# TensorE's order inside a half step of a streamed scan: contraction ahead of the second slot's mix products, dt rows ahead of the first slot's

## The chip, the cores and the metric

The kernel runs on one core of one Trainium2 chip. The metric is the device time of one execution in microseconds (us). TensorE (PE), VectorE (DVE), ScalarE (ACT) and GpSimd (POOL) run their own instruction streams and meet at semaphores; SyncE (SP) issues nearly all DMAs.

## What is computed

A two-layer model over 8 sequences of 512 steps, 256 wide. Layer 0 is a selective state-space block (inner width 512, state 128) and a gated MLP; layer 1 is an attention-like block with running sums and a mixture of 8 experts. The part that matters here is the recurrence of layer 0:

```python
def step(h, inp):
    u_t, dt_t, B_t, C_t = inp
    dA = jnp.exp(dt_t[:, :, None] * A_mean)
    dB = dt_t[:, :, None] * B_t[:, None, :]
    h = dA * h + dB * u_t[:, :, None]
    y_t = jnp.einsum('bds,bs->bd', h, C_t)
    return (h, y_t)
```

and the dense work that is folded in beside it, "mix": the output projection of layer 0, its MLP (`silu(x W1) * (x W2)`, then two 1024 x 1024 layers with exact gelu, then W3), and the attention block of layer 1.

## The kernel before

Three phases follow each other: a projection phase (to about 317 us), the stream phase (317 to 4312 us) and the expert phase. The change is in the stream phase, `stream_phase`.

**Tiling.** The state lies in SBUF with the 128 state channels on the partitions and 8 sequences x 512 inner channels along the free axis. Time goes in 8 chunks of 64 steps. A step is two half steps of four sequences, a half step two slots of two sequences: 128 half steps (`k`) and 256 slots (`n = 2k, 2k+1`) per chunk. The inner channels are split: in each slot POOL multiplies 384 of 512 channels by their decay (`decay_state`, L1612), and per half step DVE multiplies the other 128 (`keep`, L1640). Then DVE adds the outer product (`add`, L1650). The decay factors come from ACT: `exp_dve` (L1269) on a PSUM bank that PE filled with the dt rows (`e_rows`, L884, 3 rows of the array), and `exp_pool` (L1264) on a ring of four buffers filled by DMA. PE makes the outer products (`x_outer`, L870, two matmuls of 9 rows each) into two pairs of PSUM banks, and reads the new state back with C (`contract`, L896).

**Mix.** In chunk c PE, ACT and DVE also work on the dense layers of chunk c-1 (and the attention of c-2). Hand-written tables say in which slot PE makes which product. All products share one PSUM bank (`M0`), so each waits until ACT or DVE has emptied it of the one before. Most tables hold even slots: the 8 gate products (L970) are at 44, 48, ... 72; the up products (L980) at 46, 50, 54, 58, 63, 66, 71, 74; each of the 16 hidden outputs (L994 and L1008) is made in four shares, in four slots, 12 outputs of them in even slots and 4 in odd ones. After the last share ACT does a gelu (L1342, L1348) with a table load before and after it. There are 7 chunks with mix (the first of them without attention).

**Orders.** Each engine runs its list in order. PE in slot n waits for `add` of slot n (`h_ok`), then makes the outer product of slot n+2. In an even slot it also makes the dt rows of half step k+3, after waiting for `keep` of k+1 (`dve_kept`). ACT in half step k first empties the products of slots 2k-1 and 2k (`out_of_bank`), then does `exp_dve` and `exp_pool` of k+3. DVE does `add(2k)`, `keep(k+1)`, its mix of slot 2k, `add(2k+1)`, its mix of slot 2k+1. POOL's `decay_state` of slot n waits for `exp_pool`, for `add(n-4)` and for the contraction four half steps back.

The rows of the array differ by slot: for even n `x_outer` takes partitions 0 to 8 and 32 to 40, for odd n 64 to 72 and 96 to 104; `e_rows` takes 0 to 2 or 32 to 34:

```python
q = 32 * (g % 2 * PAIR + b)    # x_outer, g = n % 4
q = 32 * hf                    # e_rows
```

Of the kernel before, what the change touches and what calls it, by code (L numbers as in the profile page):

```python
# [69 lines left out]
def hold(eng, passed):  # L70

    eng.sem_inc(passed, 1)
# [486 lines left out]
def share(slots, n, count):  # L559

    at, per = slots.index(n), count // len(slots)
    return range(at * per, (at + 1) * per)
# [24 lines left out]
def stream_phase(nc, bank, d, used):  # L587
# [9 lines left out]
    with ExitStack() as ctx:  # L597
# [255 lines left out]
        def _(pe):  # L853
# [33 lines left out]
            def contract(c, k):  # L887

                t, hf = k // HALVES, k % HALVES
                if t % YBLK == 0 and hf == 0:  # L890
                    pe.wait_ge(y_cp, c * YBLKS + t // YBLK + 1)
                if t % DIAG == 0:
                    pe.wait_ge(diag_ok, (c * (CHUNK // DIAG) + t // DIAG) * 2 + hf + 1)
                at = t % YBLK
                for q in range(LANES):
                    mm = pe.matmul(bank[q * 32:(q + 1) * 32, Y0], cdiag[:, hf * LANES + q, at * BLK:(at + 1) * BLK],  # L896
                                   h[:, t % 2, hf * LANES + q], start=(at == 0 and hf == 0),
                                   stop=(at == YBLK - 1 and hf == 1))
                mm.then_inc(read_ok, 1)
# [6 lines left out]
            def bank_read(m, product, i, attn):  # L906

                at = ORDER.index((product, i)) - 1
                while not attn and ORDER[at][0] in OF_ATTENTION:
                    at -= 1  # L910
                before, j = ORDER[at]
                name, per, place_in = freed_by(before, j)
                pass_ = m - 1 if before in OF_ATTENTION else m
                if at < 0:
                    pass_ = pass_ - 1
                pe.wait_ge(S(name), pass_ * per + (FIRST + place_in + 1))

            def z(m, i, tail):
                if i == 0:
                    loaded(m, "wz")  # L920
                    pe.wait_ge(S("xT_in"), 16 * (m + 1))
                    if tail:
                        pe.wait_ge(h_ok, GROUPS + CHUNKS * SLOTS)
                        pe.wait_ge(S("x2_ok"), FIRST + m * 2)
                slot, _ = place(m, "wz")
                for k in range(KD):
                    mm = pe.matmul(bank[:, i if tail else M0], cT1[:, k, i * P:(i + 1) * P],
                                   w[:, slot, k * INNER:(k + 1) * INNER], start=(k == 0), stop=(k == KD - 1))
                mm.then_inc(S("z_ps"), 1)
# [96 lines left out]
            def turn_attended(m, k, tail):  # L1026
                if k == 0:
                    pe.wait_ge(S("xr_ok"), FIRST + (m + 1) * TT)
                    if tail:
                        pe.wait_ge(e_ok, CHUNKS * HALF_STEPS)  # L1030
                        pe.wait_ge(dve_kept, CHUNKS * HALF_STEPS)
                        pe.wait_ge(S("at_add"), FIRST + m * 2)
                for i in range(TT):
                    mm = pe.transpose(bank[:, 4 + k if tail else M0, i * P:(i + 1) * P],
                                      xn2[:, i, k * P:(k + 1) * P], k_["ident"][:])
                mm.then_inc(S("xn_ps"), 1)

            def q_and_k(m, i, tail):
                if i == 0:
                    loaded(m + 1, "qk")  # L1040
                    pe.wait_ge(S("xn_ok"), FIRST + (m + 1) * KD)
                elif i >= 2 and tail:
                    pe.wait_ge(S("qk_cp"), FIRST + m * TT + i - 1)
                slot, _ = place(m + 1, "qk")
                for k in range(KD):
                    mm = pe.matmul(bank[:, 4 + i % 2 if tail else M0], cT2[:, k, i * P:(i + 1) * P],
                                   w[:, slot, k * 2 * DIM:(k + 1) * 2 * DIM], start=(k == 0), stop=(k == KD - 1))
                mm.then_inc(S("qk_ps"), 1)
# [59 lines left out]
            def mix(m, n, attn):  # L1108
                if n in Z_AT:
                    bank_read(m, "z", Z_AT.index(n), attn)  # L1110
                    z(m, Z_AT.index(n), False)
                if attn and n in XN_AT:
                    bank_read(m, "xn", XN_AT.index(n), attn)
                    turn_attended(m - 1, XN_AT.index(n), False)
                if attn and n in QK_AT:
                    bank_read(m, "qk", QK_AT.index(n), attn)
                    q_and_k(m - 1, QK_AT.index(n), False)
                if n in GT_AT:
                    bank_read(m, "gT", GT_AT.index(n), attn)
                    turn_gated(m, GT_AT.index(n), False)  # L1120
                for pair in range(2):
                    if n == O_AT[pair][0]:
                        bank_read(m, "o", pair, attn)
                    if n in O_AT[pair]:
                        project(m, pair, O_AT[pair].index(n), False)
                if attn and n in KT_AT:
                    bank_read(m, "kT", KT_AT.index(n), attn)
                    turn_k(m - 1, KT_AT.index(n), False)
                if attn and n in QT_AT:
                    bank_read(m, "qT", QT_AT.index(n), attn)  # L1130
                    turn_q(m - 1, QT_AT.index(n), False)
                if attn and n in V_AT:
                    bank_read(m, "v", V_AT.index(n), attn)
                    values(m - 1, V_AT.index(n), False)
                if n in XT_AT:
                    bank_read(m, "xt", XT_AT.index(n), attn)
                    turn_normed(m, XT_AT.index(n), False)
                if n in GATE_AT:
                    bank_read(m, "gate", GATE_AT.index(n), attn)
                    gate(m, GATE_AT.index(n), False)  # L1140
                if n in UP_AT:
                    bank_read(m, "up", UP_AT.index(n), attn)
                    up(m, UP_AT.index(n), False)
                if attn and n in SWI_AT:
                    bank_read(m, "swi", SWI_AT.index(n), attn)
                    swiglu(m - 1, SWI_AT.index(n), False)
                if attn and n in OUT_AT:
                    bank_read(m, "out", OUT_AT.index(n), attn)
                    attended(m - 1, OUT_AT.index(n), False)
                for j in range(KH):  # L1150
                    if n == H1_AT[j][0]:
                        bank_read(m, "h1", j, attn)
                    if n in H1_AT[j]:
                        hidden_1(m, j, share(H1_AT[j], n, KH), False)
                    if n == H2_AT[j][0]:
                        bank_read(m, "h2", j, attn)
                    if n in H2_AT[j]:
                        hidden_2(m, j, share(H2_AT[j], n, KH), False)
                for pair in range(2):
                    if n == W3_AT[pair][0]:  # L1160
                        bank_read(m, "w3", pair, attn)
                    if n in W3_AT[pair]:
                        at = W3_AT[pair].index(n)
                        mlp_out(m, pair, at // 4, range(at % 4 * 2, at % 4 * 2 + 2), False)

            def body(c, m, last):
                for k in range(HALF_STEPS):
                    for n in (2 * k, 2 * k + 1):
                        pe.wait_ge(h_ok, c * SLOTS + n + 1 + GROUPS)
                        hold(pe, pe_passed)  # L1170
                        if not (last and n + 2 >= SLOTS):
                            x_outer(c + (n + 2) // SLOTS, (n + 2) % SLOTS)
                        if m is not None:
                            mix(m, n, not (isinstance(m, int) and m == 0))
                        if n % 2 == 0 and not (last and k + 3 >= HALF_STEPS):
                            pe.wait_ge(dve_kept, c * HALF_STEPS + k + 2)
                            hold(pe, pe_passed)
                            e_rows(c + (k + 3) // HALF_STEPS, (k + 3) % HALF_STEPS)
                    contract(c, k)

            e_rows(0, 0)
            e_rows(0, 1)
# [8 lines left out]
            for c in range(2, CHUNKS - 1):  # L1191
                body(c, c - 1, False)
# [1379 lines left out]
```

## Time and profile before

| | |
|---|---|
| time, median of 2 runs | 5389.93 us (5382.38 to 5397.47) |
| the profiled execution | 5389.25 us, span 5387.5 us |
| stream phase, first to last decay | 316.9 to 4308.6 us |
| first chunk (no mix) | 456.2 us |
| the seven chunks with mix | 493.9, 508.8, 505.7, 514.6, 505.1, 506.1, 501.2 us |
| busy share of the span | PE 88%, POOL 74%, DVE 72%, ACT 63% |

The chunk times are the distances between the starts of the decays of slot 0. A busy PE is not PE at its peak. The engine whose own idle time adds to the span is the one to look at; in the stream phase the table's first chunk gives the pace of POOL alone.

### The profile page before, as it was taken

Reading aid. Unit: us, or ns where it says so; the run is one execution under the profiler, and the core shown is the slowest. Engines: PE = TensorE matmul, PEld = TensorE weight load, DVE = VectorE, ACT = ScalarE, POOL = GpSimd, SP = SyncE. Lnnn points to the kernel's source line nnn. Section 1 sums busy time; section 2 is a strip of 40 time slices with the busy share of each in tenths; the row PEclk is TensorE's granted clock in tenths of the full one; section 3 lists DMA queues with packets and bytes.
Section 4 is the critical chain, followed back from the end, with each engine's and each line's share of the span. In section 5 each row is a group of like instructions: output and inputs, shape, how many; then the busy total and the mean of one; then the engine's idle time right before and its main releaser. Section 6 shows DMA issues by size and latency. Waiting matters only on the chain. (4 is left out here: it accounts for less than half of the span.)

```text
span 5387.5 us, 69474 instructions
## 1 busy us (share of the span) xinstructions
PE 4718.6 (88%) x21278; PEld 1827.4 (34%) x21278; DVE 3855.4 (72%) x4448; ACT 3391.4 (63%) x4022; POOL 4011.9 (74%) x2364
## 2 busy tenths in 40 slices
PE   8669998998999899989988998999899978569998
PEld 4301112223222222322222222222322334458886
DVE  6868888888988898879889987898898830500012
ACT  6646666777777877787777777777877643111112
POOL 0079998998999899989989998999899900243332
PEclk9855558998999999999999998999999989589999
DMA  3367766776777677767776776777677712245445
GB/s 112 123 212 262 246 239 227 272 263 235 253 249 271 237 256 254 270 220 251 261 263 232 264 261 243 247 261 266 242 252 265 257 51 63 77 166 179 176 176 184
DMA packets 316759, 1189.59 MB, mean 221 GB/s; under 512 B 77296, under 2 KB 115056, under 8 KB 305392
## 3 DMA queue, kind: packets, MB, share of 16 engines
q1 hardware_dynamic: 293456, 1070.18, 57.3%
q0 software_dynamic: 22944, 114.98, 6.1%
q8 instruction: 182, 2.98, 0.2%
q14 instruction: 177, 1.45, 0.1%
HBM read 1129.61 MB, written 89.19 MB: 226 GB/s over the span
## 5 line engine op out<-in xcount | busy, mean ns | idle before, releaser
L1612 POOL TENSOR_TENSOR s_h<-s_decay,s_h 128x768 f32<-128x768 f32 x2048 | 3708.8, 1852 | 282.8 <-ACT s_decay L1264 272.9
L1650 DVE TENSOR_TENSOR s_h<-s_h,bank 128x1024 f32<-128x1024 f32 x2048 | 2470.2, 1216 | 394.2 <-POOL s_h L1612 210.9
L1264 ACT ACTIVATE s_decay<-s_decay,s_a_neg 128x1536 f32<-128x1536 f32 x1024 | 1606.5, 1569 | 231.3 <-DMA s_decay<-dt_rows 229.8
L896 PE MATMUL bank<-s_h,s_cdiag 128*32 128x512 f32 x8192 | 1251.7, 687 | 10.8 <-ACT s_y L1276 10.7
L1269 ACT ACTIVATE bank<-bank,s_a_neg 128x512 f32<-128x512 f32 x1024 | 672.4, 657 | 637.3 <-PE bank L884 633.8
L870 PE MATMUL bank<-s_vrow,s_brow 9*128 9x512 bf16 x4096 | 844.6, 421 | 260.0 <-DVE s_h L1650 228.5
L870 PEld LDWEIGHTS bank<-s_vrow,s_brow 9*128 9x128 bf16 x4096 | 209.0, 92 | 1480.3 <-issue 1477.1
L1640 DVE TENSOR_TENSOR s_h<-bank,s_h 128x512 f32<-128x512 f32 x1024 | 699.8, 683 | 3.4 <-ACT bank L1269 3.1
L1008 PE MATMUL bank<-m_mb,m_w 128*128 128x512 f32 x1024 | 518.0, 635 | 1.4 <-ACT m_mb L1342 1.4
L994 PE MATMUL bank<-m_ma,m_w 128*128 128x512 f32 x1024 | 517.1, 634 | 0.0
L884 PE MATMUL bank<-s_drow,s_unit 3*128 3x512 bf16 x1024 | 432.2, 423 | 76.4 <-DMA s_drow<-dt_parts 46.9
L2204 ACT ACTIVATE e_hid<-bank 128x512 f32<-128x512 f32 x156 | 93.3, 598 | 454.2 <-PE bank L2063 454.2
L896 PEld LDWEIGHTS bank<-s_h,s_cdiag 128*32 128x32 f32 x8192 | 169.5, 114 | 403.8 <-issue 385.7
L2063 PE MATMUL bank<-e_pj,e_hid 128*128 128x256 f32 x1248 | 278.7, 381 | 12.0 <-issue 12.0
L2063 PE MATMUL bank<-e_cT,e_fc 128*128 128x256 f32 x1248 | 278.4, 382 | 0.8 <-DVE e_cT L2389 0.8
L884 PEld LDWEIGHTS bank<-s_drow,s_unit 3*128 3x128 bf16 x1024 | 96.4, 94 | 493.6 <-issue 471.1
L2063 PEld LDWEIGHTS bank<-e_pj,e_hid 128*128 128x128 f32 x1248 | 233.9, 190 | 50.5 <-issue 20.3
L2063 PEld LDWEIGHTS bank<-e_cT,e_fc 128*128 128x128 f32 x1248 | 238.9, 191 | 34.1 <-issue 1.2
L994 PEld LDWEIGHTS bank<-m_ma,m_w 128*128 128x128 f32 x1024 | 181.2, 194 | 200.6 <-issue 200.5
L1008 PEld LDWEIGHTS bank<-m_mb,m_w 128*128 128x128 f32 x1024 | 180.7, 194 | 198.1 <-issue 195.9
L2000 POOL MEMSET e_eps<- 128x1 f32 x1 | 0.1, 98 | 327.7 <-POOLq L2498 327.7
L2389 DVE COPY e_cT<-bank 128x256 f32<-128x256 f32 x39 | 16.6, 425 | 299.9 <-PE bank L2123 299.9
(229 smaller groups left out, 4096.5 us busy)
## 6 DMA issues: line engine op xcount, KB each, us to landing
s_decay<-dt_rows SPq DMA_DIRECT2D x1024, 768.0 KB, 5.6
m_w<-in_units SPq DMA_DIRECT2D x210, 512.0 KB, 5.5
s_vrow<-v_parts SPq DMA_DIRECT2D x1024, 36.0 KB
slots<-in_fill SPq DMA_DIRECT2D x512, 64.5 KB, 4.5
s_brow<-b_parts SPq DMA_DIRECT2D x1024, 9.0 KB
v_parts<-p_part SPq DMA_DIRECT2D x24, 512.0 KB, 3.0
m_w<-w_scaled SPq DMA_DIRECT2D x16, 512.0 KB, 4.9
e_got<-expert_out SPq DMA_DIRECT2D x8, 1024.0 KB, 7.1
```

Source lines behind the costliest of these rows:

```text
L870: mm = pe.matmul(bank[:, X0 + n % 2 * PAIR + b], brow[q:q + PAIRS, buf, hf, at * STATE:(at + 1) * STATE], vrow[q:q + PAIRS, buf, hf, at * ...
L884: pe.matmul(bank[:, E0 + hf], unit[q:q + PARTS], drow[q:q + PARTS, buf, t % STEPS], start=True, stop=True).then_inc(e_ps, 1)
L896: mm = pe.matmul(bank[q * 32:(q + 1) * 32, Y0], cdiag[:, hf * LANES + q, at * BLK:(at + 1) * BLK], h[:, t % 2, hf * LANES + q], start=(at ...
L994: mm = pe.matmul(bank[:, j % 4 if tail else M0], w[:, slot, k * P:(k + 1) * P], ma[:, k], start=(k == 0), stop=(k == KH - 1))
L1008: mm = pe.matmul(bank[:, j % 4 if tail else M0], w[:, slot, k * P:(k + 1) * P], mb[:, k], start=(k == 0), stop=(k == KH - 1))
L1264: act.activation(decay[:, k % RING], decay[:, k % RING], ACT.Exp, scale=a_neg[:, 1:2]).then_inc(decay_ok, 1)
L1269: act.activation(bank[:, E0 + k % HALVES], bank[:, E0 + k % HALVES], ACT.Exp, scale=a_neg[:, 1:2]).then_inc(e_ok, 1)
L1612: pool.tensor_tensor(h[:, t % 2, g * PAIR:(g + 1) * PAIR, DCOLS:], decay[:, k % RING, g % 2 * PAIR:(g % 2 + 1) * PAIR], h[:, (t + 1) % 2, ...
L1640: dve.tensor_tensor(h[:, t % 2, hf * LANES:(hf + 1) * LANES, 0:DCOLS], bank[:, E0 + hf].rearrange("p (b d) -> p b d", b=LANES), h[:, (t + ...
L1650: dve.tensor_tensor(h[:, t % 2, g * PAIR:(g + 1) * PAIR], h[:, t % 2, g * PAIR:(g + 1) * PAIR], bank[:, X0 + n % 2 * PAIR:X0 + (n % 2 + 1) ...
L2063: mm = pe.matmul(dst, lhs(k), rhs(k), start=(k == 0), stop=(k == n - 1))
L2204: act.activation(hid[:, r, 2 * m:2 * m + 2].rearrange("p m t -> p (m t)"), bank[:, m], ACT.Gelu).then_inc(up_ok, 1)
```

## The change

In PE's half step the two slots' work is put in another order. In the even slot the dt rows (with their wait) go ahead of the mix products; in the odd slot the contraction goes ahead of the mix products. Nothing is added or taken away, and no other engine's list changes.

```diff
@@ body(c, m, last) of the tensor engine
                         if not (last and n + 2 >= SLOTS):
                             x_outer(c + (n + 2) // SLOTS, (n + 2) % SLOTS)
-                        if m is not None:
-                            mix(m, n, not (isinstance(m, int) and m == 0))
+                        if n % 2 == 1:
+                            contract(c, k)
                         if n % 2 == 0 and not (last and k + 3 >= HALF_STEPS):
                             pe.wait_ge(dve_kept, c * HALF_STEPS + k + 2)
                             hold(pe, pe_passed)
                             e_rows(c + (k + 3) // HALF_STEPS, (k + 3) % HALF_STEPS)
-                    contract(c, k)
+                        if m is not None:
+                            mix(m, n, not (isinstance(m, int) and m == 0))
```

## Rows read from the trace of the kernel before

**Rows 1.** Groups of POOL: first chunk (316.9:773.2), sixth chunk (2796.1:3301.2); busy, mean ns, idle.

```profile
L1612 POOL TENSOR_TENSOR s_h<-s_decay,s_h 128x768 f32<-128x768 f32 x257 | 457.4, 1825 | 0.7 <-ACT s_decay L1264 0.4
...
L1612 POOL TENSOR_TENSOR s_h<-s_decay,s_h 128x768 f32<-128x768 f32 x257 | 468.3, 1863 | 38.6 <-ACT s_decay L1264 38.2
```

**Rows 2.** Waits of POOL, fourth chunk: 1775.9:1868, 1868:1938, 1938:2281.5; total, times, longest.

```profile
POOL s_h L1612 <- ACT s_decay L1264: 15.6, 9, 7.8
...
POOL s_h L1612 <- ACT s_decay L1264: 6.9, 7, 2.6
...
POOL s_h L1612 <- ACT s_decay L1264: 15.7, 15, 2.3
```

**Rows 3.** Timeline, a gate period: start, duration, instruction, idle before and releaser.

```profile
1903.64 0.39 PE L870 MATMUL bank<-s_vrow,s_brow 9*128 9x512 bf16 x2 [1.03 <-DVE s_h L1650]
1903.96 1.98 PE L970 MATMUL bank<-m_cT,m_w 128*128 128x512 f32 x4
...
1905.88 0.39 PE L884 MATMUL bank<-s_drow,s_unit 3*128 3x512 bf16 x1
...
1907.51 1.98 PE L980 MATMUL bank<-m_cT,m_w 128*128 128x512 f32 x4
1907.81 1.56 ACT L1264 ACTIVATE s_decay<-s_decay,s_a_neg 128x1536 f32<-128x1536 f32 x1
...
1909.50 5.40 POOL L1612 TENSOR_TENSOR s_h<-s_decay,s_h 128x768 f32<-128x768 f32 x3 [0.89 <-ACT s_decay L1264]
1909.61 0.75 DVE L1698 SCALAR_TENSOR_TENSOR m_ma<-bank,m_half_s,m_mb 128x512 f32<-128x512 f32 x1 [0.45 <-PE bank L980]
...
1910.28 1.21 DVE L1650 TENSOR_TENSOR s_h<-s_h,bank 128x1024 f32<-128x1024 f32 x1
...
1911.64 0.39 PE L870 MATMUL bank<-s_vrow,s_brow 9*128 9x512 bf16 x2 [0.82 <-DVE s_h L1650]
```

**Rows 4.** Timeline, two even slots without a product (PE behind, PE waiting).

```profile
3197.25 0.39 PE L870 MATMUL bank<-s_vrow,s_brow 9*128 9x512 bf16 x2
...
3197.48 0.38 PE L884 MATMUL bank<-s_drow,s_unit 3*128 3x512 bf16 x1
...
3260.48 0.39 PE L870 MATMUL bank<-s_vrow,s_brow 9*128 9x512 bf16 x2
3261.08 0.37 PE L884 MATMUL bank<-s_drow,s_unit 3*128 3x512 bf16 x1 [0.21 <-DVE s_h L1640]
```

**Rows 5.** Timeline, last two shares of a hidden output and its gelu.

```profile
3190.46 1.98 PE L1008 MATMUL bank<-m_mb,m_w 128*128 128x512 f32 x4
...
3194.02 1.98 PE L1008 MATMUL bank<-m_mb,m_w 128*128 128x512 f32 x4
...
3194.97 1.28 ACT L1346 ACT_TABLE_LOAD   x1
...
3196.26 0.69 ACT L1348 ACTIVATE m_ma<-bank,m_sh 128x512 f32<-128x512 f32 x1
...
3198.85 1.56 ACT L1264 ACTIVATE s_decay<-s_decay,s_a_neg 128x1536 f32<-128x1536 f32 x1
```

**Rows 6.** Timeline of POOL, sixth chunk: stalls behind gelus.

```profile
3177.69 21.41 POOL L1612 TENSOR_TENSOR s_h<-s_decay,s_h 128x768 f32<-128x768 f32 x12 [0.86 <-ACT s_decay L1264]
3200.55 24.97 POOL L1612 TENSOR_TENSOR s_h<-s_decay,s_h 128x768 f32<-128x768 f32 x14 [1.45 <-ACT s_decay L1264]
...
3246.55 16.09 POOL L1612 TENSOR_TENSOR s_h<-s_decay,s_h 128x768 f32<-128x768 f32 x9 [1.32 <-ACT s_decay L1264]
```

**Rows 7.** Waits of the whole span: ACT's for the dt rows.

```profile
ACT bank L1269 <- PE bank L884: 633.8, 467, 9.6
```

**Rows 8.** Timeline, fourth chunk: POOL behind late dt rows.

```profile
2021.74 3.61 POOL L1612 TENSOR_TENSOR s_h<-s_decay,s_h 128x768 f32<-128x768 f32 x2 [2.28 <-ACT s_decay L1264]
```

**Rows 9.** Timeline, an odd slot whose product waits for the shared bank.

```profile
3180.13 1.98 PE L1089 MATMUL bank<-m_u,m_w 128*128 128x512 f32 x4 [0.53 <-DVE m_u L1754]
```

## Prediction, written before the changed kernel was run

> **What bounds the kernel now.** I read the busy time by stretch first, then POOL's groups, POOL's waits, and last the timelines of the places where POOL stands still. In the first chunk, which has no mix, POOL's 257 decays fill the chunk: 457.4 us busy, 0.7 us idle [rows 1]. That is a pace of 456.2 / 256 = 1.78 us a slot, 3.57 us a half step. The chunks with mix take some 505 us, about 50 us more. Of this, 38.6 us is POOL's idle time in the sixth chunk, 38.2 of it waiting for ACT's exponential `exp_pool`; decays slowed by neighbours are most of the rest [rows 1]. So POOL sets the pace, and what the change does to the time is what it does to the moment at which ACT has the decay factors ready. In the fourth chunk those waits are 15.6 us in the first 92 us, 6.9 us in the gate stretch and 15.7 us after it [rows 2].
>
> In the first stretch ACT is simply full; PE's order hardly touches it. The other two are chains through PE:
>
> A gate period, four slots [rows 3]. `add` ends, 0.15 us later the outer product starts (1903.64), 0.32 us later the gate product (1903.96), 1.92 us later the dt rows (1905.88). The contraction and the next outer product follow, then the up product (1907.51). DVE stands 0.45 us for it (1909.61), then does the next `add` (1910.28), whose end starts the next gate's outer product (1911.64). From 1903.64 to 1911.64 is 8.00 us, against 4 x 1.78 = 7.13 for POOL: the chain add, gate, contraction, up, `hidden`, add is closed and is what this stretch runs at. The gate also goes through ACT to `exp_pool` (1907.81) and POOL's stall of 0.89.
>
> A hidden output [rows 5]. Two shares of a product lie 3.56 us apart (3190.46, 3194.02): with a product in every even slot PE needs 3.55 to 3.56 us a half step, just POOL's 3.57, so PE neither gains nor loses. The last share ends about 3195.93, ACT's gelu starts at 3196.26 (its table load, begun 3194.97, ends 3196.25), another table load and `exp_dve` follow, `exp_pool` runs 3198.85 to 3200.41 and POOL starts at 3200.55 after 1.45 us of stall [rows 5, 6]. In the sixth chunk 8 of the 12 outputs that end in an even slot have such a stall; three of them are shown [rows 6].
>
> **The change, part by part.** Nothing is added; the costs are in what now stands in front of what.
>
> 1. Dt rows ahead of the product, PE behind. Before, the dt rows started together with the next outer product, in other rows of the array: both start at about 1905.88, so they cost PE nothing [rows 3]. Now they follow the outer product of slot 2k+2, which holds partitions 0 and 32, where they need one of the two. Where the two stand in that order already, the dt rows start 3197.48 - 3197.25 = 0.23 us behind [rows 4]. The product then needs its 0.32 us behind them. So product and everything after it slip by 0.23 us, and PE's half step grows from 3.55 to 3.78 us, over POOL's 3.57. The page "TensorE: Matmul & The Clock Gate" of the Trainium skill, in "Part 3: Packing small matmuls", says that a weight load overlaps matmuls in flight only when their row group differs. By that rule the change gives the overlap up; the trace agrees, with 0.23 us for the shared group and nothing for the other.
>
> 2. Dt rows ahead of the product, PE waiting on `add`. `keep` comes after that `add`, and the dt rows wait for it: they start 3261.08 - 3260.48 = 0.60 us after the outer product [rows 4]. Before, the product hid this wait. The product slips by 0.60 us. Queued behind it are the product, the next outer product and the contraction.
>
> 3. The gate stretch. For the four periods whose gate and up are both in even slots, the gate slips 0.60 (PE waits there, 0.82 to 1.03 us idle) and the up 0.23: 8.00 becomes 8.83. The other periods have every second up in an odd slot, PE behind, and slip 0.46 per eight slots, twice. Sum 4 x 0.83 + 2 x 0.46 = 4.2 us a chunk. Since the chain is closed, no cover is left.
>
> 4. Hidden outputs in even slots. Where PE is behind all through a run of four shares, the last ends 4 x 0.23 = 0.92 later. ACT's own table load held the gelu about 0.2 us beyond the product, and that load now comes early, as the dt rows of the half step before are ready sooner. Net 0.7, 8 times: 5.6 us a chunk. Four outputs do not stall now; there the chain from the end of a decay is `add` 1.21, 0.15 and 0.32 to the product, 1.92, and 4.4 to POOL (4.62 from 3195.93 to 3200.55 less the tie of 0.2), 8.0 us [rows 3, 5, 6], against the 5 x 1.78 = 8.9 that POOL leaves, a slack of 0.9, and they slip 0.60 + 3 x 0.23 = 1.3: 0.35 each, 1.4 us. Between runs PE has empty slots and recovers, so slips don't add up over runs. Sum 7.0.
>
> 5. Other products that ACT empties in even slots just ahead of a POOL stall (some four: transposes, the first gate), about 0.25 us each: 1.0.
>
> 6. Contraction ahead of odd products. PE's sum is unchanged. The product comes 1.0 us later, the contraction's length (1907.51 - 1905.88 less two times 0.32 [rows 3]). The odd hidden outputs have seven slots to POOL's need, not six, and the dt rows that ACT then wants come no later: 0. Where the product waits for the shared bank, the contraction now fills the wait, 0.53 us here [rows 9]; DVE's reads of odd products come later, mostly with DVE ahead. I take 0 for both, between -1 and +3 us a chunk. The state is freed sooner, for which nobody waits.
>
> 7. What it gains. ACT waits 633.8 us in all for the dt rows [rows 7], but almost all of that is ACT running ahead. POOL feels it where no product has to be emptied: 2.28 us in the worst place [rows 8], a few tenths elsewhere. I take 1.5 us a chunk, between 1 and 4.
>
> Sum: 4.2 + 7.0 + 1.0 - 1.5 = 10.7 us a chunk, x 7 = 75 us. The profiled execution took 5389.25 us (span 5387.5), the median of the runs is 5389.93. 5389.5 + 75 gives 5465 us, 1.4% slower. SP's and POOL's lists are untouched; the weights' loads wait for products made three half steps earlier, so 1 us later is covered.
>
> **Rivals.**
> - A: faster. ACT's lead decides: with the dt rows 2 us earlier, its exponentials and table loads run ahead, and the stall behind a gelu shrinks by the 0.2 us tie, with the 4 us of part 7 in full, while PE's slips vanish in waits for `add`. For: ACT's 633.8 us. Against: the gelu still stands behind its product. 7 x (4 + 8 x 0.2) = 39, so 5351 us. It decides if outer product to product stays at 0.32 us with the dt rows between.
> - B: slower by more than 2%. The slips add up: every even hidden output pays the whole 1.3 us (12 x 1.3 = 15.6), and odd products a further 3 us by holding DVE: 4.2 + 15.6 + 1 + 3 - 1.5 = 22.3 a chunk, 156 us, 5546 us. For: PE at 3.78 no longer keeps up with 3.57. Against: the empty slots.
> - C: it does nothing to the time. POOL's pace covers all slips: 5390 us. Against: the gate chain is closed at 8.00.
>
> **How the numbers follow.** Forecast 0.62, B 0.20, C 0.10, A 0.08. About 2% is what a measurement here can tell from no change. The forecast's own range is 5425 to 5498: gains of 4 rather than 1.5 and gelus at 0.4 at the low end, gelus at 0.9 and +3 us at the high end. The range that should hold the time 8 in 10 is 5395 to 5525: it cuts half of A and C, and B's far half. Slower by over 2% (above 5498): 0.22; faster by over 2%: 0.01; within: 0.77.
>
> **What would show it.** In the changed profile: outer product to product 0.55 us in an even slot with PE behind and 0.92 with PE waiting; two shares 3.78 us apart; the gate period 8.8 us; gelu stalls of POOL near 2.1 where 1.45 stood; ACT's wait for the dt rows far under 633.8. The forecast is wrong if the first of these stay at 0.32, or if POOL's idle time in a chunk doesn't grow by about 10 us.

## The result and the profile after

The changed kernel is slower: 5554.47 us (median of 2 runs, 5545.54 to 5563.4) against 5389.93, a ratio of 1.0304 with a 95% interval of 1.0266 to 1.0342, so +164 us where the forecast had +75 and its upper end +135. The profiled execution took 5563.4 us, its span 5561.6. All of it lies in the seven chunks with mix: the first chunk takes 456.5 us (456.2 before), the expert phase is unchanged, and the mix chunks take 508.3, 521.7, 539.9, 539.5, 525.5, 532.0 and 542.6 us, 13 to 41 us more each.

The waits of the kernel before that matter here, and the same of the kernel after (total us, times, longest):

```profile
POOL s_h L1612 <- ACT s_decay L1264: 272.9, 223, 7.8
POOL s_h L1612 <- DVE s_h L1650: 8.7, 8, 2.3
PE bank L884 <- DVE s_h L1640: 28.6, 36, 20.9
```

```profile
POOL s_h L1613 <- ACT s_decay L1265: 411.2, 227, 7.8
POOL s_h L1613 <- DVE s_h L1651: 50.8, 59, 3.5
ACT bank L1270 <- PE bank L884: 512.5, 338, 9.5
PE bank L884 <- DVE s_h L1641: 51.2, 129, 21.0
```

(Lines of the kernel after are one higher from L1174 on.) POOL's wait for ACT's decay factors grew by 138 us, and its wait for DVE's `add`, nearly absent before, by 42. These two are the loss: 180 us more idle time of POOL, against a span 174 us longer; the decays themselves take what they took (3703 us in all, 3709 before). ACT waits less for the dt rows, 512.5 us for 633.8 [rows 7], as part 7 said, and it does not help. PE stands waiting for `keep` 129 times, not 36 (one wait of 21 us, at the start of the stream phase, is in both).

The gate period, of the kernel after (timeline, fourth chunk), the counterpart of [rows 3]:

```profile
1939.50 0.39 PE L870 MATMUL bank<-s_vrow,s_brow 9*128 9x512 bf16 x2 [0.83 <-DVE s_h L1651]
...
1940.10 0.37 PE L884 MATMUL bank<-s_drow,s_unit 3*128 3x512 bf16 x1 [0.21 <-DVE s_h L1641]
1940.40 1.98 PE L970 MATMUL bank<-m_cT,m_w 128*128 128x512 f32 x4
...
1943.63 0.39 PE L870 MATMUL bank<-s_vrow,s_brow 9*128 9x512 bf16 x2
...
1943.86 0.38 PE L884 MATMUL bank<-s_drow,s_unit 3*128 3x512 bf16 x1
...
1944.16 1.98 PE L980 MATMUL bank<-m_cT,m_w 128*128 128x512 f32 x4
...
1945.94 7.18 POOL L1613 TENSOR_TENSOR s_h<-s_decay,s_h 128x768 f32<-128x768 f32 x4 [1.61 <-ACT s_decay L1265]
...
1948.29 0.39 PE L870 MATMUL bank<-s_vrow,s_brow 9*128 9x512 bf16 x2 [0.82 <-DVE s_h L1651]
```

Outer product to product is 0.90 us where PE waited and 0.53 where it was behind (forecast 0.92 and 0.55), the period 1939.50 to 1948.29 is 8.79 us (forecast 8.83). The last shares of a hidden output, its gelu and POOL's stall, of the kernel after, for [rows 5, 6]:

```profile
3294.26 1.98 PE L1008 MATMUL bank<-m_mb,m_w 128*128 128x512 f32 x4
...
3298.03 1.99 PE L1008 MATMUL bank<-m_mb,m_w 128*128 128x512 f32 x4
...
3300.05 0.69 ACT L1349 ACTIVATE m_ma<-bank,m_sh 128x512 f32<-128x512 f32 x1 [2.23 <-PE bank L1008]
...
3304.33 12.47 POOL L1613 TENSOR_TENSOR s_h<-s_decay,s_h 128x768 f32<-128x768 f32 x7 [2.01 <-ACT s_decay L1265]
```

Shares lie 3.77 us apart (forecast 3.78), and the stall is 2.01 us where 1.45 stood (forecast near 2.1). Each local slip was right. Over all mix chunks the medians are 0.90 us (133 places) and 0.54 us (432 places). What was wrong is how many places pay for them, and what else goes wrong behind them.

### The profile page after: what moved, and what is told of

Same layout as the page of the kernel before. It is cut to its first block and busy times, and to the rows that moved or that the text cites. A ratio compares the mean times of both kernels' runs of the same rounds, so it can differ in the third digit from the quotient of the medians.

```text
span 5561.6 us, 69474 instructions
## 1 busy us (share of the span) xinstructions
PE 4901.4 (88%) x21278; PEld 1857.0 (33%) x21278; DVE 3851.4 (69%) x4448; ACT 3378.1 (61%) x4022; POOL 4005.6 (72%) x2364
## 3 DMA queue, kind: packets, MB, share of 16 engines
q14 instruction: 177, 1.45, 0.1%
## 5 line engine op out<-in xcount | busy, mean ns | idle before, releaser
L1270 ACT ACTIVATE bank<-bank,s_a_neg 128x512 f32<-128x512 f32 x1024 | 670.0, 654 | 515.1 <-PE bank L884 512.5
L994 PE MATMUL bank<-m_ma,m_w 128*128 128x512 f32 x1024 | 531.1, 649 | 0.0
L2011 POOL DMA_INDIRECT e_pj<-in_pj,e_rows x39 | 37.5, 961 | 255.9 <-PE bank L2064 247.4
```

The costliest lines, as they stand in the source:

```text
L994: mm = pe.matmul(bank[:, j % 4 if tail else M0], w[:, slot, k * P:(k + 1) * P], ma[:, k], start=(k == 0), stop=(k == KH - 1))
L1270: act.activation(bank[:, E0 + k % HALVES], bank[:, E0 + k % HALVES], ACT.Exp, scale=a_neg[:, 1:2]).then_inc(e_ok, 1)
```

## The experiments

All differences below are against runs of the kernel before on the same chip, with a median of 5379 to 5386 us there. Chunks that are named by number are counted from 0, so that chunks 1 to 7 are those with mix.

**The two moves one by one.** Only the dt rows' move, and only the contraction's:

```diff
+ if n % 2 == 0 and ...: (wait for keep, e_rows)      # e1: dt rows ahead of mix
  if m is not None: mix(...)
- if n % 2 == 0 and ...: (wait for keep, e_rows)
+ if n % 2 == 1: contract(c, k)                       # e2: contraction ahead of mix
  if m is not None: mix(...)
- contract(c, k)
```

> Only the dt rows (with their wait for keep) go ahead of the even slot's mix products; the contraction stays behind the odd slot's. Theory (the dt rows carry the loss, by two slips of the product behind them, 0.23 us where PE is behind and 0.60 us where it waits for add): 5520 to 5560 us, near the whole change; gate stretch 7 to 10 us a chunk longer, outer product to product 0.55 and 0.92 us. Rival (the contraction ahead of odd products carries it, by holding DVE and ACT for 1 us): 5390 to 5430 us.

> Only the contraction goes ahead of the odd slot's mix products; the dt rows stay behind the even slot's. Theory: 5385 to 5405 us, since only products in odd slots move, by 1.0 us, and nobody on POOL's path waits for them. Rival (contraction carries the loss): 5500 us or more.

The dt rows alone: 5540.3 us, ratio 1.030 (1.0253 to 1.0347), +155. The contraction alone: 5457.8, 1.0126 (1.0094 to 1.0157), +72. So the dt rows' move is nearly the whole loss, and its terms, 75 us, were half of what it costs. The contraction's move is not the free one that part 6 took it for, but the two do not add (155 + 72 is well over 164). In the profiles of these kernels the difference lies in slots 44 to 143: there the contraction's move alone lengthens the seven chunks by 60 us, and on top of the dt rows' move by 22. Why is open.

**The shared rows and the wait for `keep`.** The whole change with the dt rows on partitions 64 and 96, which the outer product ahead of them does not use; and the kernel before with only the wait for `keep` ahead of the product, the dt rows staying behind it:

```diff
- q = 32 * hf                                         # e3, in e_rows and in the loads
+ q = 64 + 32 * hf
+ pe.wait_ge(dve_kept, ...)                           # e4
  if m is not None: mix(...)
- pe.wait_ge(dve_kept, ...)
  e_rows(...)
```

> The whole change, but the dt rows lie on partitions 64 to 66 and 96 to 98 instead of 0 to 2 and 32 to 34, so they no longer share rows of the array with the outer product that now stands ahead of them. Theory: with PE behind, the dt rows start with the outer product, product 0.32 to 0.35 us after the outer product, two shares 3.56 us apart; with PE waiting the wait for keep stays (0.60 us to the dt rows, 0.92 to the product). 5440 to 5490 us. If shared rows cost nothing: 5545 to 5565. If they are all of it: 5390 to 5400.

> The kernel before, with only the wait for keep moved ahead of the even slot's products; the dt rows themselves stay behind them. Theory: outer product to product 0.32 us with PE behind, about 0.65 with PE waiting for add, so gate periods of 8.3 us instead of 8.0, no slip inside runs of shares: 5405 to 5440 us. If the wait is the whole loss: 5540 or more. If it is hidden: 5385 to 5395.

Without shared rows 5528.7 us, 1.0272 (1.0232 to 1.0313): by the ratios 17 us under the changed kernel, by the medians 26, and the two intervals together allow anything from 13 us over it to 47 under. I had expected more, 5440 to 5490 us. The edit does what it should: with PE behind, the product starts 0.32 us after the outer product (median of 430 places) where it started after 0.54. So the 0.23 us are real in the trace, but taking them away gives back little. The wait alone: 5415.8, 1.0054 (1.0035 to 1.0072), +30, as expected.

**Which term was mis-sized.** The dt rows' move in one stretch of the chunk only: slots 44 to 74, 76 to 230, and all others.

```diff
+ early = m is not None and 44 <= n < 76              # e13; e14: 76 <= n < 232; e15: n < 44 or n >= 232
+ if not early: mix(...)
  if n % 2 == 0 and ...: (wait for keep, e_rows)
+ if early: mix(...)
```

> The kernel before, with the dt rows ahead of the product only in the even slots 44 to 74 (gates and ups). The prediction put 4.2 us a chunk here, 7 x 4.2 = 29, without a fall of the clock: about 5415 us. By the run with the filler the clock adds about 13 us: up to 5430. Rival (this stretch's loss was larger, since DVE's late adds are carried on into the next one): over 5440.

> The kernel before, with the dt rows ahead of the product only in the slots 76 to 230 (the 16 hidden outputs, the four swiglu products and the two attended ones). The prediction put 7.0 us a chunk here, 7 x 7.0 = 49: about 5435 us if that term was sized right. Rival (the term was too small, since the slips of one run are carried into the next): over 5455. Rival (too large): under 5415.

> The kernel before, with the dt rows ahead of the product only in the slots under 44 and from 232 on (the last products of the MLP, projections, transposes and the attention's products). The prediction put 1.0 less 1.5 us a chunk here, 7 x -0.5 = -3.5: 5382 us. The theory now (where product stands on product, PE gets later from slot to slot, DVE's add with it, until POOL waits for the add: the changed kernel's waits of POOL for add grew from 8.7 to 50.8 us, in slots 255, 0 and 37 among others; and nothing comes back from earlier dt rows): 3 to 5 us a chunk, 5405 to 5420 us.

Measured, by the ratios: gate stretch 1.0093 (1.0070 to 1.0116), +50 us where the term says 29; hidden outputs 1.0118 (1.0095 to 1.0140), +63 where it says 49; the rest 1.0085 (1.0044 to 1.0126), +46 where it says -3.5. The sum is 159, the move as a whole 161 by its ratio: the three add up, and each term is measured by itself. The largest miss, 50 of some 85 us, is the stretch that I had put down as a small gain. It is also the least certain: its five runs took 5405 to 5466 us.

For the hidden outputs the trace shows the slip in its place. The stalls of POOL six slots behind the last share go, in most chunks, from 0.86 to 1.86 us (output ending in slot 82), 0.87 to 2.0 (126), 0.86 to 1.46 (184) and 1.45 to 2.2 (196): 0.6 to 1.1 us more each, where the sum had 0.7. Others did not grow, and the one ending in slot 100 grew by 13 us in the seven chunks, mostly through slow scans of DVE, told at the end.

Why the rest costs: first, there POOL comes to wait for `add`. Slots 31 to 37 of the fourth chunk (transposes and projections in nearly every slot), first the kernel before, then the one with the move in the rest only; timeline, POOL and DVE:

```profile
1855.96 0.69 DVE L1687 TENSOR_TENSOR m_xa<-m_xa,bank 128x512 f32<-128x512 f32 x1 [0.84 <-PE bank L946]
1856.04 3.66 POOL L1612 TENSOR_TENSOR s_h<-s_decay,s_h 128x768 f32<-128x768 f32 x2 [0.18 <-ACT s_decay L1264]
1856.57 1.21 DVE L1650 TENSOR_TENSOR s_h<-s_h,bank 128x1024 f32<-128x1024 f32 x1
```

```profile
1867.92 0.69 DVE L1690 TENSOR_TENSOR m_xa<-m_xa,bank 128x512 f32<-128x512 f32 x1 [0.91 <-PE bank L946]
1868.52 1.21 DVE L1653 TENSOR_TENSOR s_h<-s_h,bank 128x1024 f32<-128x1024 f32 x1
...
1869.81 1.83 POOL L1615 TENSOR_TENSOR s_h<-s_decay,s_h 128x768 f32<-128x768 f32 x1 [0.76 <-DVE s_h L1653]
```

DVE stands for PE's product (L946), and `add` of slot 33 stands behind that. Before, this `add` ended at 1856.57 + 1.21 = 1857.78, and the decay of slot 37, which waits for it, was the second of POOL's row. By the trace it began 0.08 us after the `add` ended, which is also what it takes where POOL stands waiting for an `add`, and this is so in all seven mix chunks. So the chain product, DVE, `add`, POOL had no slack left at slot 37, and POOL's idle time showed next to nothing. With the slip POOL stands 0.76 us. The changed kernel has such waits for `add` in all seven chunks at slot 37 (11.2 us together), at 255 and 0 behind the 16 slots that each hold a share of the MLP's last product (5.0 us), and at 209 to 212 (12.8 us).

Second, these waits are far longer where PE runs at its lower clock, and POOL's waits for ACT grow as well. Slots 12 to 43, one row a chunk (us; busy us of PE, PEld, DVE, ACT, POOL with instructions; granted clock; DMA share; GB/s): the fifth chunk of the kernel before, then the fifth and the seventh of the kernel with the move in the rest only, whose profile is of the slowest of its five runs:

```profile
2314.60:2381.80 67.20, 58.84 (x317) 21.07 (x309) 56.49 (x66) 57.36 (x93) 58.36 (x33) 0.92 0.62 214
```

```profile
2336.10:2414.30 78.20, 71.39 (x300) 24.44 (x292) 55.07 (x63) 57.65 (x92) 58.31 (x33) 0.72 0.51 186
...
3384.20:3452.70 68.50, 60.06 (x313) 21.04 (x306) 56.21 (x65) 57.26 (x92) 58.36 (x33) 0.90 0.60 212
```

In the seventh chunk the clock is what it was before (0.90), and the stretch is 1.1 us longer (67.4 before); in the fifth it fell from 0.92 to 0.72, and the stretch is 11 us longer. POOL's wait at slot 37 is 0.3 to 0.8 us in the three chunks in which PE had its full clock from slot 29 to 37, and 1.9 to 2.6 us in the other four (0.74 to 0.90). Slots 12 to 43 make 44 us of this run's excess of 78 us, with 19 us more of waits for `add`, 25 us more for ACT, and 130 us more at 1.2 GHz. The five runs point the same way: the fastest has the highest clock of its whole span (0.884), the slowest the lowest (0.876). So much of this term may be the clock and not the slip; no run holds the clock there, and how the 46 us divide is not shown.

**The clock in the gate stretch.** Busy time and granted clock from the end of `add` 44 to the end of `add` 76, one row a chunk (columns as above; a clock of 1.00 is 2.4 GHz). First before, then after:

```profile
1878.30:1943.10 64.80, 58.41 (x280) 16.63 (x272) 61.28 (x66) 46.43 (x54) 58.05 (x33) 1.00 0.69 242
...
sum 457.70, PE 412.75 PEld 117.30 DVE 428.73 ACT 325.77 POOL 405.09; mean PE 58.96 PEld 16.76 DVE 61.25 ACT 46.54 POOL 57.87
```

```profile
1391.10:1461.60 70.50, 63.45 (x272) 17.61 (x272) 60.56 (x65) 45.77 (x53) 55.92 (x32) 0.98 0.62 219
1921.70:1990.60 68.90, 61.69 (x272) 17.28 (x272) 60.70 (x65) 45.77 (x53) 55.95 (x32) 1.00 0.64 222
2452.70:2527.10 74.40, 66.72 (x273) 18.59 (x272) 59.80 (x66) 45.78 (x53) 55.88 (x32) 0.93 0.59 209
...
sum 505.80, PE 455.69 PEld 126.61 DVE 422.69 ACT 321.72 POOL 393.46; mean PE 65.10 PEld 18.09 DVE 60.38 ACT 45.96 POOL 56.21
```

At full clock the stretch grew from 64.8 to 68.9 us, by 4.1, the predicted 4.2. But only one of the seven chunks stayed at full clock (before: five). In the others PE fell to 1.2 GHz for a while, and they took up to 74.4 us. PE's own waits hardly changed. In the fourth chunk, before and after (window of the stretch):

```profile
PE bank L870 <- DVE s_h L1650: 5.5, 7, 1.1
```

```profile
PE bank L870 <- DVE s_h L1651: 4.8, 6, 1.3
PE bank L884 <- DVE s_h L1641: 1.1, 5, 0.2
```

Nor did its idle share: 9.9% before, 10.5% in the changed kernel's chunk at full clock, 10.0% and 10.3% in the two shown in which the clock fell. With the dt rows' move in this stretch only, PE is idle 6.0 of 71.3 us (8.4%) in the fourth chunk, and the clock falls in all seven chunks (0.89 to 0.95). So why the clock falls more often after the change is open. To test that the lower clock costs this time, PE gets something to do while it waits for `add`:

```diff
+ if m is not None and n in (48, 52, 56, 60, 68):     # e7, the changed kernel otherwise
+     bank_read(m, "gate", GATE_AT.index(n), ...)
+     for _ in range(12):
+         pe.matmul(bank[:, M0, :P], unit[:], unit[:], start=True, stop=True)
  pe.wait_ge(h_ok, c * SLOTS + n + 1 + GROUPS)
```

> The changed kernel, with 12 matmuls of 128 columns that compute nothing of use put in front of PE's wait for add in slots 48, 52, 56, 60 and 68 (they wait for the shared bank to be empty, which the gate product behind them does anyway, and the gate product overwrites them). Theory (PE's granted clock falls to 1.2 GHz in the gate stretch because PE now stands idle in each gate slot, and each such piece of 3.4 us costs 1.6 us): with PE busy there, no piece at the lower level between slot 48 and 72, the stretch from the end of add 44 to the end of add 76 near 68.9 us in every chunk (the changed kernel: 68.9 to 74.3, mean of chunks 2 to 7 is 72.0), 5554 less 7 x 3.1, about 5532. Rival (the lower clock is only a sign of waits whose cause lies elsewhere): pieces may go, but the stretch stays near 72 and the time at 5554. If the filler holds up the outer product, the stretch grows by up to 5 x 0.5 us a chunk and the time goes to about 5570.

Timeline of PE in a gate slot, and the same windows as above, of that kernel:

```profile
1941.58 0.84 PE L1175 MATMUL bank<-s_unit 128*128 128x128 bf16 x12
1942.47 0.39 PE L873 MATMUL bank<-s_vrow,s_brow 9*128 9x512 bf16 x2
1943.07 0.37 PE L887 MATMUL bank<-s_drow,s_unit 3*128 3x512 bf16 x1 [0.21 <-DVE s_h L1648]
```

```profile
1384.80:1453.60 68.80, 65.63 (x332) 20.64 (x332) 60.85 (x65) 45.78 (x53) 55.99 (x32) 1.00 0.65 225
...
2450.10:2519.30 69.20, 65.66 (x332) 20.64 (x332) 60.52 (x66) 45.80 (x53) 55.97 (x32) 1.00 0.62 223
...
sum 483.60, PE 461.40 PEld 145.17 DVE 425.66 ACT 321.76 POOL 393.86; mean PE 65.91 PEld 20.74 DVE 60.81 ACT 45.97 POOL 56.27
```

With twelve useless matmuls (0.84 us, just filling the wait) the clock is 1.00 in chunks 2 to 7, and the stretch takes 68.8 to 69.2 us in each of them. The seven together are 505.8 - 483.6 = 22.2 us shorter, and stand 25.9 over before, near the predicted 29. So in this stretch the lower clock is a cause of the loss, and with PE's waits in the gate slots filled it does not fall there. The whole kernel took 5541.8 us, 1.0299 (1.0276 to 1.0322), 13 us less; this difference is within the intervals. By the profiles, slots 144 to 231 took 14 us more in the seven chunks, so some of the 22 us is lost again there.

**Contraction ahead of odd products.** Where did the contraction-only kernel lose? Its timeline in the third chunk, slots 129 to 136:

```profile
1547.82 1.07 PE L896 MATMUL bank<-s_h,s_cdiag 128*32 128x512 f32 x8
...
1552.52 1.93 PE L896 MATMUL bank<-s_h,s_cdiag 128*32 128x512 f32 x8 [2.71 <-ACT s_y L1277]
...
1554.39 3.78 PE L994 MATMUL bank<-m_ma,m_w 128*128 128x512 f32 x4
...
1558.79 1.22 DVE L1651 TENSOR_TENSOR s_h<-s_h,bank 128x1024 f32<-128x1024 f32 x1 [3.01 <-PE bank L870]
...
1561.18 1.82 POOL L1613 TENSOR_TENSOR s_h<-s_decay,s_h 128x768 f32<-128x768 f32 x1 [1.95 <-ACT s_decay L1265]
```

The same place in the kernel before (PE):

```profile
1542.03 1.98 PE L994 MATMUL bank<-m_ma,m_w 128*128 128x512 f32 x4
1544.80 1.06 PE L896 MATMUL bank<-s_h,s_cdiag 128*32 128x512 f32 x8 [0.79 <-ACT s_y L1276]
```

In four half steps of a chunk the contraction opens a new accumulation and waits until ACT has copied the old one out of its bank (`y_cp`). Before, the product ran during that wait, and 0.79 us of it was left. Now the product stands behind it: 2.71 us of nothing, then contraction and share at 1.2 GHz (1.93 for 1.07, 3.78 for 1.98), DVE 3.01 us without an outer product, and POOL 1.95. Two kernels, both made from the contraction-only one, put the product first again, one in the slots with this wait, one also where the next product follows close behind an odd one:

```diff
- if n % 2 == 1: contract(c, k)
+ first = n % 64 == 1                      # e8 (slots 1, 65, 129, 193); e9: n in (1, 39, 43, 129, 201, 203)
+ if n % 2 == 1 and not first: contract(c, k)
  if m is not None: mix(...)
+ if first: contract(c, k)
```

> The contraction-only kernel (5457.8 us), but with the product first, as before, in the four half steps of a chunk in which the contraction opens a new accumulation and waits for ACT's copy of the old one (slots 1, 65, 129, 193; a product stands only in 1 and 129). Theory (ahead of the odd product the contraction brings its own wait with it: in slot 129 PE stands 3.0 us for that copy with the product behind it, then runs at half clock): the 3.1 us a chunk between slots 128 and 146 and the 1.0 us of slots 0 to 8 go, 7 x 4 = 28, about 5430 us; half-clock time at slots 131 and 132 goes too. Rival (only the contraction's own 1.0 us counts): the stretch keeps 2 us of its 3.1, about 5450.

> The contraction-only kernel (5457.8 us), with the product first in slots 1, 39, 43, 129, 201 and 203: the two with the wait for ACT's copy, and four odd products whose bank the next product wants one to three slots later. Theory (an odd product that has another close behind it is on the chain, and the contraction's 1.0 us ahead of it is paid): beside the 28 us of the kernel without the copy's wait, the 2.9 us a chunk of slots 44 to 60 and the 2.5 us of slots 206 to 218 go, 7 x 5 = 35, so 5390 to 5405 us, the time before. Rival (those stretches lose their time to the clock or to the other odd slots): 5425 to 5440, as without the copy's wait alone.

The slots 128 to 146 took 33.85 us (mean of chunks 2 to 7) before, 36.94 with the contraction ahead, and 33.85 again in the first of these kernels: the wait for the copy is the whole loss there. Yet its time, 5451.3 us, 1.0130 (1.0096 to 1.0164), did not fall measurably, as slots 32 to 44 and 203 to 212 lost 2.5 and 1.0 us a chunk more than in the contraction-only kernel (one profile of each); why is open. The second took 5431.7, 1.0099 (1.0082 to 1.0115), +50 for +72, where 5390 to 5405 was expected: what its rival said, with 203 to 212 at 16.5 us (before 16.4, contraction only 18.4). How the changed kernel looks there, slots 201 to 209 (the attended products, L1103), fourth chunk:

```profile
2237.59 1.94 PE L896 MATMUL bank<-s_h,s_cdiag 128*32 128x512 f32 x8
...
2239.46 3.78 PE L1103 MATMUL bank<-m_w,m_u 128*128 128x256 f32 x8
...
2243.28 0.69 DVE L1760 SCALAR_TENSOR_TENSOR m_x<-m_x,bank 128x512 f32<-128x512 f32 x1 [3.12 <-PE bank L1103]
2243.88 2.34 DVE L1651 TENSOR_TENSOR s_h<-s_h,bank 128x1024 f32<-128x1024 f32 x2
...
2252.10 3.60 POOL L1613 TENSOR_TENSOR s_h<-s_decay,s_h 128x768 f32<-128x768 f32 x2 [3.15 <-DVE s_h L1651]
```

Contraction, then product, both at half clock, DVE 3.12 us waiting for it with two `add` behind, a second such product, and POOL 3.15 us for an `add` that it had not waited for before. This is a chunk with the lower clock there; in three others POOL waits 0.2 to 0.3 us at this slot.

**Do the causes add?** The changed kernel with the filler and with the product first in the six slots:

> The changed kernel with two things taken back together: the filler matmuls of the gate slots (alone: 5541.8 us), and the product ahead of the contraction in slots 1, 39, 43, 129, 201 and 203 (in the contraction-only kernel this took 26 us off). Theory (the causes are separate and add up): 5542 less 26, about 5516 us; the stalls at slots 136 and 142 and the 3 us wait for ACT's copy of y in slot 129 are gone. Rival (with the dt rows first the odd products hold nothing more, since PE is late anyway): 5535 to 5545. Rival (the two parts make each other worse, as late odd products keep PE from recovering what the dt rows cost): under 5500.

5513.5 us, 1.0242 (1.0206 to 1.0277): 28 us under the filler alone, near the expected 5516. So putting the six places right gives about as much in the changed kernel as alone, 28 us by the medians against 26 in the contraction-only kernel; in both pairs the intervals still overlap. The rival, that late dt rows hide late odd products (5535 to 5545), did not come: all four runs took 5508 to 5531 us. That the contraction's move costs so little on top of the dt rows' (5554 to 5540) must then come from other places; which ones was not tried.

**Can it be turned into a gain?** Three kernels from the one before. The contraction put behind the even product, in the dense even slots from 44 to 230 (ups and shares), or only behind the ups; and the filler where the kernel before runs at 1.2 GHz:

```diff
  if m is not None: mix(...)
+ if n in LATE: contract(c, k - 1)         # e6: ups and shares; e10: 46, 50, 54, 58, 66, 74
...
- contract(c, k)
+ if n + 1 not in LATE: contract(c, k)     # n: the odd slot; otherwise it is made in the next
```

> The kernel before, but in the chosen even slots from 44 to 230 the contraction of the half step before stands behind that slot's product, not ahead of the outer product (chosen are the even slots with an up product or a share of a hidden output that have another product one or two slots before them). So the contraction's 1.0 us leaves the way from one product to the next. Theory (PE's order sets the chain through the product, and every us taken out of it comes back where POOL stands still for that chain): the gate period falls from 8.00 to POOL's 7.13, so the gate stretch (end of add 44 to end of add 76) from 64.8 to about 60, and the stalls behind hidden outputs shrink by up to 1.0 us each: together 5 to 12 us a chunk, 5305 to 5355 us. Rival (the dt rows, now 1.0 us later, or a state freed later hold ACT and POOL as much as the product's 1.0 us gave): 5380 to 5420. Rival (the granted clock falls in more places as PE's waits get longer): over 5400, with more than 389 us at the lower level in the chunks with mix.

> The kernel before, with the contraction of the half step before put behind the up product in the slots 46, 50, 54, 58, 66 and 74, and nowhere else (the run with 30-odd chosen slots gave 5418.6 us: it won 3.5 us in the gate stretch and lost more behind hidden outputs). Theory: the gate stretch (end of add 44 to end of add 76) stays at 61.3 us, and the stretches behind slot 76 at their times of before: POOL then gains the 2.3 us a chunk that it gained between slots 44 and 84, 7 x 2.3 = 16, about 5367 us (0.3% faster). Rival: the losses behind slot 84 come from the gate stretch being shorter (what came with slack now runs into it): 5385 to 5420.

> The kernel before, with 12 matmuls of 128 columns of no use (0.84 us together) ahead of PE's wait for add in slots 0, 1, 12, 14, 111, 112, 200, 201, 213, 214, 223, 224, 251, 253 and 255, behind a wait for the shared bank to be empty. These are slots in or behind which the kernel before runs PE at 1.2 GHz (30.7 to 61.4 us in each of the chunks 2 to 7) right when products begin again. Theory (a piece of the lower clock costs about half its length wherever PE's products are on the chain): the half-clock time of the chunks with mix falls from 389 us to 150 to 250, and the time by a quarter to a half of that fall, 35 to 120 us: 5270 to 5350 us. Rival (there PE has slack, and its clock costs nothing): 5375 to 5395. Rival (the filler is too short to keep the clock, or holds up the outer products): no fall, 5390 to 5430.

Both late contractions shorten the gate stretch to 61.3 us in every chunk from the second mix chunk on (64.8 before). The first loses more behind hidden outputs: 5418.6, 1.0067 (1.0041 to 1.0093). The second took 5379.9 us, 0.9982 (0.9964 to 1.0001): the best kernel of the study, by 6 us, which its interval does not quite tell from nothing. The first came out as its first rival says. The second falls between its theory (5367) and its rival (from 5385). The kernel before with the filler ran 314 us at 1.2 GHz in the mix chunks where 389 stood (pieces that begin there), and took 5394.9 us, 1.0016 (1.0001 to 1.0031): no gain, and not the 35 to 120 us expected. That refutes what I had come to think, that half-clock time always costs half its length. It does not show that it costs nothing. By the profiles, slots 0 to 31 have 80 us less of it and took 505.6 us in the seven chunks for 513.4, some 8 us less. But slots 124 to 143 took 1.6 us more in each of chunks 2 to 7, behind the filler of slots 111 and 112, and five scans were slow where three were.

## Why the prediction was wrong, step by step

- **What bounds the kernel** stood: all of the loss is POOL's idle time. But I read only POOL's waits for ACT. The second way into POOL, product to DVE to `add`, had 8.7 us of waits and so looked free; at slot 37 it had no slack, in any of the seven chunks.
- **Parts 1 and 2** (0.23 and 0.60 us): right to 0.03 us. The shared rows, weighed at length, are worth some 20 us, which the intervals do not tell from nothing; the wait for `keep` alone costs 30.
- **Part 3** (gate stretch, 29 us): right at full clock, 25.9 us with the filler. The sum has no term for the granted clock, which fell in six of seven chunks where it had fallen in two: 22 us in the stretch by the filler, and 50 us (38 to 62) for the term as a whole in its own run. The rows at hand did not give it, since PE's waits in the gate slots are as long after as before.
- **Part 4** (hidden outputs, 49 us): mechanism and place right, mis-sized by a quarter, 63 (51 to 75). "Between runs PE has empty slots" is not so everywhere: by the tables the outputs ending in slots 100 and 118 are followed at once by the next, in 102 and 120.
- **Parts 5 and 7** (the rest, -3.5 us): this step failed most, 46 us (24 to 68). Part 5 counted 0.25 us each for four products, and the dense slots of the attention and of the projections were never walked through. What the runs show in its place is POOL waiting for `add` and longer for ACT, most where the clock is low; how much of it the clock makes is open. Whether part 7's gain exists is not shown: stalls that shrank in the changed kernel sum to 5.3 us a chunk, but a stall can also shrink because POOL is late already.
- **Part 6** (contraction, 0): it failed as a mechanism. I counted what the contraction takes, 1.0 us, and not what it waits for, up to 2.71 us in slot 129. Taken alone it costs 72 us; in the whole change it is 14 us over the dt rows alone, within the intervals.
- **Rival B** came nearest, 5546 us, and by part of its mechanism: odd products do hold DVE (3 us a chunk allowed, 26 to 28 us in seven chunks measured). Its other part, every hidden output paying 1.3 us, is not what happened, and it has no term for the clock, so its number is near in part by luck. Its chance of 0.20 was too low, above all since every term that I could not see in the rows was taken as zero or as a gain.
- **The range**: its low end, 5425, is not what its own terms give (4.2 + 3.2 + 1.4 + 1.0 - 4.0 = 5.8 us a chunk, 5430 us); this changes nothing, as the time lies above the high end.

## What to carry to other kernels

When an instruction is moved ahead of others, move its waits too: list each semaphore that it waits for at each place of the loop, the rare ones as well (here one half step in 32), and who then stands behind it. A wait that shows few microseconds is not slack: before calling a chain free, subtract the end of its last link from the start of the work that needs it, at every dense stretch and not only at those that already stall. And where a closed chain goes through TensorE with waits in every period, leave room in the range for its granted clock: here it fell in two of seven chunks before and in six after, with waits of the same length. Read it stretch by stretch, in every run.

## What the runs showed of the hardware

The same scan on DVE takes 1.7 us or 7.0. Timeline of the kernel before, DVE and POOL, sixth chunk and then fifth chunk, same slot:

```profile
3005.54 1.72 DVE L1726 TENSOR_TENSOR_SCAN m_qk<-m_mask,m_u 128x520 f32<-128x520 f32 x1
...
3006.10 6.34 POOL L1612 TENSOR_TENSOR s_h<-s_decay,s_h 128x768 f32<-128x768 f32 x3
```

```profile
2490.21 10.68 POOL L1612 TENSOR_TENSOR s_h<-s_decay,s_h 128x768 f32<-128x768 f32 x6
...
2494.97 7.01 DVE L1726 TENSOR_TENSOR_SCAN m_qk<-m_mask,m_u 128x520 f32<-128x520 f32 x1
...
2503.18 1.82 POOL L1612 TENSOR_TENSOR s_h<-s_decay,s_h 128x768 f32<-128x768 f32 x1 [2.29 <-DVE s_h L1650]
```

The scan starts 0.57 us before the end of one of POOL's decays in both. In the fast case it gets in at that end, and POOL's next decay is late instead (three take 6.34 us, not 5.39). In the slow one POOL's decays follow each other until POOL has to stop for an `add` that stands behind the scan, at 2490.21 + 10.68 = 2500.89; the scan ends 1.1 us after that. Both operands of the scan are in SBUF. The Trainium skill, page "SBUF — State Buffer", section "SBUF: two separate sides", says that such an instruction and one of GpSimd that reads SBUF exclude each other for a whole instruction; the traces agree, and show more, that DVE can lose to several of POOL's instructions in a row. Which of the two happens varies by chunk and run. A slow scan costs POOL some 5 to 6.5 us; in chunks 2 to 7 the profile of the kernel before has three of them, those of the changed kernel and of the contraction-only one four each. It is part of the spread between profiles: the run with the move in the rest only has six slow scans, the one with the move in the gate stretch only has one. That the port is the cause is argued from the times alone; it was not tried.
